# Attention and FFN on one Trainium2 core: chunks, fillers and split parts moved at the seams

## The chip, the core and the metric

The kernel runs on one core of a Trainium2 chip. The core has TensorE (PE, with its weight loads PEld), VectorE (DVE), ScalarE (ACT), GpSimd (POOL) and SyncE (SP), which issues most DMAs. The metric is the device time of one launch in microseconds (us). The kernel before takes 742.26 us, the median of three runs (741.28 to 743.70).

## What is computed

`x` has 1024 tokens of 256 numbers. A layer norm and an FFN add half their result to it, a layer norm and an attention add theirs, and a second layer norm with the same FFN adds half again:

```python
x = x + 0.5 * _L0_ffn_ref(_layernorm(x), router_w, router_bias, Wu, Wg, Wd, Su, Sg, Sd)
x = x + _L0_attn_ref(_layernorm(x), wq_sem, wk_sem, wq_geo, wk_geo, wv, wo, gate_logit)
x = x + 0.5 * _L0_ffn_ref(_layernorm(x), router_w, router_bias, Wu, Wg, Wd, Su, Sg, Sd)

# FFN: 16 experts, each token goes to the best 2 by logits + bias; one shared expert of 256
logits = flat @ router_w.T
out += combine[:, e] * ((silu(flat @ Wu[e]) * (flat @ Wg[e])) @ Wd[e])
# attention: 16 heads, causal, over 1024 tokens
scores = g * (qs @ ks.T) / 8 + (1 - g) * (rope(qg) @ rope(kg).T) / 8
out = (softmax(scores) @ v) @ wo
```

## The kernel before

Products that need full precision are split: ACT copies a value to `hi` (fp32r), DVE or POOL subtracts to get `lo`, and PE adds hi·hi, hi·lo and lo·hi, three matmuls for each product. Tokens are transposed on PE, so each norm ends with `turn` (PE), `high` (ACT) and `low` (DVE).

The program is three blocks of code with a barrier of all five engines between them: the first FFN (`ffn_phase`, names f1), the attention (`attention_phase`, names at; what it shares with the FFN ahead of it is in `Start`, names st), and the second FFN (f2, named f in the profile like the first). Inside a block each engine runs its instructions in the order in which they are written, held back by semaphores alone. Nothing else sets the order.

An FFN goes through these stages. The **head** norms the tokens and turns them; PE runs fillers (`keep_busy`, 128x512 bf16 products of ones that nobody reads) until the tokens are there. The **route** computes logits (L893, L898), takes the best two on DVE, ranks tokens on PE (`rank_tokens`, L933, L935), builds one-hot rows on DVE (`hot_rows`, L739) and inverts the slots on PE (L944). The result is `sources` (L789), the token numbers of 31 blocks of 128 rows, and `w_at` (L795), the expert of each block, which PE loads into registers (L958). The two halves of the shared expert run beside it: `up_gate` (PE), `silu_unit` and `high_unit` (ACT), `product` and `rest` (DVE), `project_down` (PE). The **blocks** follow: POOL gathers 128 tokens (L577), PE turns them (L969), multiplies by the expert's weights (L979), and so on for 31 blocks. The **tail** does the second half of the shared expert, and POOL gathers the results back (L594), 16 times; DVE adds them to `x` (L849, L852).

At the end of the first FFN each tile of `x` is normed as it is done, and the opening of the attention is started there. Its queries and keys come in eight chunks (`PRO_CHUNKS`): X chunks are the columns that get rotated (`rope`, six operations of 128x512), S chunks are not rotated; both in two halves of the tokens. Rotated columns are split and go to `all_qk` by eight DMAs for each half (`geo_move`, L227). The S chunks of the second half run after the barrier, in the banks M.

The attention then walks over eight groups of two heads. In a group each of 16 rows of tiles has scores (PE), a maximum (`lows`, DVE L1496), an exponential (`exps`, ACT L1369), transposes (PE L1637), and hi and lo parts (ACT L1378, DVE L1507). Beside them the table `BESIDE` places the X, S and V (value) chunks of the next or this group, the products with the values (PV) and the output projection (W). After the last group come one more product with values (`values_product`), the norm and turn of the first four tiles, and the last W chunks.

## Time and profile before

| What | us |
| --- | --- |
| Median of three runs | 742.26 |
| Lowest, highest | 741.28, 743.70 |
| The profiled execution | 743.03 |
| Its span in the trace | 741.3 |
| Busy: PE, DVE, ACT, POOL | 665.4, 483.8, 395.4, 287.8 |

The page gives busy times as shares of the span: PE 90%, DVE 65%, ACT 53%, POOL 39%. A busy PE also counts fillers and matmuls at half clock. The 1.7 us between span and time lie outside the trace.

In the trace the first FFN takes from 0 to about 138, the attention from 138.6 to about 631, and the second FFN the rest.

### The profile page before, as it was taken

Reading aid. Unit: us, or ns where it says so; the run is one execution under the profiler, and the core shown is the slowest. Engines: PE = TensorE matmul, PEld = TensorE weight load, DVE = VectorE, ACT = ScalarE, POOL = GpSimd, SP = SyncE. Lnnn points to the kernel's source line nnn. Section 1 sums busy time; section 2 is a strip of 40 time slices with the busy share of each in tenths; the row PEclk is TensorE's granted clock in tenths of the full one; section 3 lists DMA queues with packets and bytes.
Section 4 is the critical chain, followed back from the end, with each engine's and each line's share of the span. In section 5 each row is a group of like instructions: output and inputs, shape, how many; then the busy total and the mean of one; then the engine's idle time right before and its main releaser. Section 6 shows DMA issues by size and latency. Waiting matters only on the chain. (4 is left out here: it accounts for less than half of the span.)

```text
span 741.3 us, 11799 instructions
## 1 busy us (share of the span) xinstructions
PE 665.4 (90%) x3884; PEld 565.7 (76%) x3884; DVE 483.8 (65%) x1291; ACT 395.4 (53%) x884; POOL 287.8 (39%) x257
## 2 busy tenths in 40 slices
PE   8989977579999989989989999998998998879990
PEld 5768854468889879879878888987987987558870
DVE  5743368547857767785775775777678678853444
ACT  4154423457647656575674764756667564334430
POOL 1076356245324436435433432543643000056325
PEclk8799998789999999999999999999999999999995
DMA  8846631603033031130321303303113000856624
GB/s 288 317 111 174 122 96 55 156 29 72 19 83 71 1 101 42 31 100 2 72 58 42 72 6 95 72 1 100 27 46 71 2 0 30 284 196 168 143 93 142
DMA packets 36747, 66.50 MB, mean 90 GB/s; under 512 B 5904, under 2 KB 17040, under 8 KB 36560
## 3 DMA queue, kind: packets, MB, share of 16 engines
q1 hardware_dynamic: 32176, 53.42, 24.4%
q0 software_dynamic: 4512, 12.33, 7.4%
q8 instruction: 33, 0.54, 0.3%
q14 instruction: 26, 0.21, 0.1%
HBM read 37.68 MB, written 11.27 MB: 66 GB/s over the span
## 5 line engine op out<-in xcount | busy, mean ns | idle before, releaser
L1369 ACT ACTIVATE at_probs<-at_S,at_low 128x128 f32<-128x128 f32 (+7 forms) x128 | 95.3, 745 | 44.7 <-DVE at_low L1496 44.4
L1507 DVE TENSOR_TENSOR at_pt<-at_TR,at_pt 128x512 fp32r<-128x512 f32 (+1 forms) x192 | 100.7, 553 | 18.5 <-ACT at_pt L1378 16.0
L1496 DVE CUSTOM_DVE_ANT_0 at_S<-at_S,st_mask 128x128 f32<-128x128 f32 (+7 forms) x128 | 96.4, 753 | 10.2 <-PE at_S L1606 10.0
L1378 ACT ACTIVATE at_pt<-at_TR 128x512 fp32r<-128x512 f32 (+1 forms) x192 | 87.2, 490 | 22.0 <-PE at_TR L1637 21.5
L1637 PE MATMUL at_TR<-all_consts,at_probs 128*128 128x128 f32 x576 | 84.6, 275 | 13.1 <-DVE at_pt L1507 12.4
L577 POOL DMA_INDIRECT f_rows<-xn_dram,f_sources x62 | 59.6, 961 | 78.6 <-DVE f_sources L789 51.3
L1637 PEld LDWEIGHTS at_TR<-all_consts,at_probs 128*128 128x128 f32 x576 | 66.8, 141 | 22.9 <-issue 16.8
L211 POOL TENSOR_TENSOR st_rot<-st_rot,st_cs 128x512 f32<-128x512 f32 x15 | 19.2, 1282 | 157.0 <-ACT st_x L1392 152.6
L1604 PE MATMUL at_S<-all_qk 128*128 128x512 f32 (+1 forms) x192 | 72.1, 376 | 0.2 <-ACT at_probs L1369 0.2
L1604 PE MATMUL at_M<-at_pt,at_v 128*128 128x512 f32 x192 | 67.7, 353 | 0.9 <-DVE at_pt L1507 0.9
L1606 PE MATMUL at_S<-all_qk 128*128 128x512 f32 (+1 forms) x192 | 66.8, 348 | 0.0
L1332 POOL TENSOR_TENSOR st_rot<-st_rot 128x512 f32<-128x512 f32 x28 | 35.5, 1290 | 80.6 <-ACT st_rot L1411 80.6
L1605 PE MATMUL at_S<-all_qk 128*128 128x512 f32 (+1 forms) x192 | 66.7, 348 | 0.0
L1606 PE MATMUL at_M<-at_pt,at_v 128*128 128x512 f32 x192 | 66.7, 347 | 0.0
L1605 PE MATMUL at_M<-at_pt,at_v 128*128 128x512 f32 x192 | 66.4, 346 | 0.0
L979 PE MATMUL f_bank<-un_w_routed,f_xt 128*128 x248 | 64.0, 381 | 0.9 <-ACT f_xt L644 0.9
L816 DVE TENSOR_TENSOR f_b_hid<-f_bank,f_b_silu 128x128 f32<-128x128 f32 x62 | 18.1, 292 | 66.1 <-ACT f_b_silu L650 66.1
L1517 DVE SCALAR_TENSOR_TENSOR all_x<-at_M,at_inv,all_x 128x256 f32<-128x256 f32 x128 | 55.4, 476 | 3.9 <-PE at_M L1606 3.9
L1604 PE MATMUL at_M<-all_xh,st_wqk 128*128 128x512 f32 x112 | 47.3, 422 | 6.1 <-POOL st_wqk L1324 5.6
L1544 DVE TENSOR_TENSOR at_ot<-at_M,at_ot 128x512 fp32r<-128x512 f32 x31 | 21.4, 692 | 42.7 <-ACT at_ot L1425 42.7
L594 POOL DMA_INDIRECT f_rows<-y_dram,f_slots x32 | 30.9, 965 | 44.6 <-DMA y_dram<-f_rows 35.5
L979 PEld LDWEIGHTS f_bank<-un_w_routed,f_xt 128*128 128x128 f32 x248 | 42.4, 190 | 4.7 <-issue 1.4
(222 smaller groups left out, 1734.5 us busy)
## 6 DMA issues: line engine op xcount, KB each, us to landing
all_qk<-st_rot SPq DMA_DIRECT2D x120, 128.0 KB, 2.4
un_w_routed<-in_w_ffn SPq DMA_DIRECT2D x16, 768.0 KB, 11.3
y_dram<-f_rows SPq DMA_DIRECT2D x30, 256.0 KB, 2.5
st_raw_qk<-in_w_qk SPq DMA_DIRECT2D x9, 512.0 KB, 3.6
st_raw_vo<-in_w_v SPq DMA_DIRECT2D x8, 256.0 KB, 2.9
st_raw_vo<-in_w_o SPq DMA_DIRECT2D x8, 256.0 KB, 3.0
f_w_raw<-in_w_ffn SPq DMA_DIRECT2D x4, 384.0 KB, 5.1
xn_dram<-f_rows SPq DMA_DIRECT2D x3, 512.0 KB, 6.7
```

Of the source, the lines that this page charges most:

```text
L577: pool.indirect_dma_start(out=rows[:, j % SLOTS, :], out_offset=None, in_=xn_dram[:], in_offset=bass.IndirectOffsetOnAxis(ap=sources[:, j: ...
L979: last = pe.matmul(bank[:, 2 + j % 2, 0:2 * F], xt[:, j % 2, k * P:(k + 1) * P], w_routed[:, bass.ds(w_of[j] + 2 * k * F, 2 * F)], start=( ...
L1332: pool.tensor_tensor(rot[:, 2 * which, :], rot[:, 2 * which, :], rot[:, 2 * which + 1, :], ALU.subtract).then_inc(geo_lo, 1)
L1369: act.activation(probs_of(i, n), scores_of(i, n), ACT.Exp, bias=low[:, i % 4:i % 4 + 1], scale=-1.0, accum_out=total[:, i % 4:i % 4 + 1]). ...
L1378: act.activation(pt_cells(HI, i // QT, kt0, n, i % QT), TR[:, (BATCH[i] + c) % 2, 0:n, :], ACT.Copy)\
L1496: dve.tensor_tensor_reduce(scores_of(i, n), scores_of(i, n), mask[:, N - n:N], 1.0, 3.0e38, ALU.add, ALU.min, low[:, i % 4:i % 4 + 1]).the ...
L1507: dve.tensor_tensor(pt_cells(LO, i // QT, kt0, n, i % QT), TR[:, (BATCH[i] + c) % 2, 0:n, :], pt_cells(HI, i // QT, kt0, n, i % QT).bitcas ...
L1517: op = dve.scalar_tensor_tensor(at, M[:, bank, j * D:(j + 1) * D], inv_of(par, hh, i + j, 1), at, ALU.mult, ALU.add)
L1604: pe.matmul(out, left[0], right[0], start=start, stop=False)
L1605: pe.matmul(out, left[0], right[1], start=False, stop=False)
L1606: return pe.matmul(out, left[1], right[0], start=False, stop=stop)
L1637: last = pe.transpose(TR[:, (BATCH[i] + c) % 2, k, :], row[:, (kt0 + k) * P:(kt0 + k + 1) * P], ident[:])
```

## The change

There are five parts. Lines of the new code are about ten to thirty higher than those of before.

1. **Head of the first FFN.** The 24 fillers become 20, and three more after each of three marks of the norm on DVE (the sixth and eighth tile's statistics, then `veps`). `x` comes from an array laid out so that each of the four loads is contiguous.
2. **Route, both FFNs.** On DVE `product(0)` goes from ahead of the rank wait to behind the one-hot rows, and `rest`, `product(1)` and the copy of the logits go behind `sources`. ACT takes both `silu` units ahead of both `high` units. The fillers ahead of the inversion become 7 instead of 10. `project_down(1)` goes behind the register load and the first token block. The eight fillers ahead of the blocks go away.
3. **Tail of the first FFN and opening of the attention.** `add_shared(1)` moves from tile 2 to tile 4, the lows of the first half to tile 4. PE waits for the shared adds at tile 5 and no longer ahead of tile 0, and runs both S chunks there. The second half's `rope` on DVE, both `geo_low` of the first half on POOL and their DMAs move behind the barrier; the loads of the next weights move ahead of it, and so does the table load of the exponential. Behind the barrier the second S chunks go to the banks TR, and the first two V chunks go to two banks of S, both ahead of the first scores. PE's wait for POOL's zeros (`pt_zero`) moves behind the scores. The first group leaves V 0 and V 1 out of its table.
4. **End of the attention.** The last product with the values is made in the bank S 0 in two parts; 15 matmuls of 256 columns run ahead of the last tile's row, the rest behind it. The lows of the first half of the tokens move behind the barrier.
5. **Head of the second FFN.** ACT splits the first shared weights ahead of its `high` copies; PE takes the router product of the first half ahead of the turns; DVE does four lows instead of two.

The diff, cut to its core:

```diff
-BUSY_HEAD, BUSY_ROUTE, BUSY_GATHER, BUSY_TAIL, BUSY_HALF = 24, 10, 8, 5, 12
+BUSY_HEAD, BUSY_STATS, BUSY_ROUTE, BUSY_TAIL, BUSY_HALF = 20, 3, 7, 5, 12
...
+    def next_loads(self, sp):
+        w_qk, _, w_o, _, _ = self.from_dram
+        sp.wait_ge(self.wqk_lo, 1)
+        sp.dma_start(self.raw_qk[:], w_qk[1]).then_inc(self.qk_loaded, 16)
+        sp.wait_ge(self.wv_lo, 1)
+        sp.dma_start(self.raw_vo[:], w_o[0]).then_inc(self.o_loaded, 16)
...
             if start is not None:
+                pool.wait_ge(x_updated, NT)
                 start.rope(pool, 0)
-                for which in range(2):
-                    start.geo_low(pool, 0, which)
...
+                act.wait_ge(w_loaded[0], 16)
+                act.activation(w_hi[:, 0:WCOLS], w_raw[:, 0:WCOLS], ACT.Copy).then_inc(whi_ready, 1)
                 for b in range(KD, 2 * KD):
                     norm.high(act, b)
...
-                for b in range(KD, 2 * KD):
+                for b in range(2 * KD):
                     norm.low(dve, b)
...
-            product(0)
             dve.wait_ge(ranks_ready, 1)
...
-                    if t >= 1:
+                    if t >= 1 and t != 4:
                         start.norm.tile_scaled(dve, t - 1)
-                    if t == 5:
+                    if t == 3:
+                        start.norm.tile_scaled(dve, t)
+                    if t == 4:
                         for b in range(KD):
                             start.norm.low(dve, b)
...
-                start.rope(dve, 1)
...
+            if begun is None:
+                keep_busy(7, BUSY_HEAD)
+                pe.wait_ge(norm.stats_done, NT - 2)
+                keep_busy(7, BUSY_STATS)
+                pe.wait_ge(norm.stats_done, NT)
+                keep_busy(7, BUSY_STATS)
+                pe.wait_ge(norm.veps_ready, 1)
+                keep_busy(7, BUSY_STATS)
+            else:
+                keep_busy(7, BUSY_HALF)
...
-            project_down(1)
...
-            pe.wait_ge(sources_ready, 1)
             pe.wait_ge(prod_done, 2)
-            keep_busy(3, BUSY_GATHER)
...
-                pe.wait_ge(shared_added, 4)
                 for t in range(NT):
                     start.norm.turn(pe, t)
...
                     if t == 5:
-                        start.project(pe, ("S", 0, 0), chunk_bank(("S", 0, 0)))
-                start.project(pe, ("S", 1, 0), chunk_bank(("S", 1, 0)))
+                        pe.wait_ge(shared_added, 4)
+                        for is_k in range(2):
+                            start.project(pe, ("S", is_k, 0), chunk_bank(("S", is_k, 0)))
...
-            for which in range(2):
-                start.geo_low(dve, 1, which)
+            start.rope(dve, 1)
+            for is_k in range(2):
+                start.sem_low(dve, is_k, 1, TR[:, is_k, :, :].rearrange("p q n -> p (q n)"))
             lows((0, 0, 0))
...
-            pe.wait_ge(pt_zero, 4)
             for is_k in range(2):
-                pe.wait_ge(m_read, is_k + 1)
-                start.project(pe, ("S", is_k, 1), M[:, is_k, :])
+                start.project(pe, ("S", is_k, 1), TR[:, is_k, :, :].rearrange("p q n -> p (q n)"))
+            pe.wait_ge(wv_lo, 1)
+            for c in range(2):
+                project_values(c, S[:, 2 + c, :], None)
             for i in range(2):
                 scores((0, 0, i), 0, PRO_READS.index(("S", 1, 0)) + 1 if i == 0 else None)
+            pe.wait_ge(pt_zero, 4)
...
+                        if last and (hh, i) == (1, NT - 1):
+                            pe.wait_ge(pt_lo, batch_of(g, 1, NT - 2))
+                            last_values(range(QT + 1), 0, 2 * P)
...
-            for b in range(KD):
-                after.low(dve, b)
```

DVE in the route of each FFN, from the one-hot rows on, before (hid and hid_lo are `product` and `rest`):

```order
L739 TENSOR_TENSOR f_row_hot<-all_consts,f_row_of 128x512 x4
L716 TENSOR_TENSOR f_hid_lo<-f_hid,f_hid_hi 128x512
L785 COPY f_logit<-f_bank 128x128
L786 TENSOR_TENSOR f_logit<-f_bank,f_logit 128x128
L712 TENSOR_TENSOR f_hid<-f_bank,f_silu 128x512
L789 CAST f_sources<-f_bank 128x31
L791 TENSOR_TENSOR f_passed<-f_ends,all_consts 1x496
L716 TENSOR_TENSOR f_hid_lo<-f_hid,f_hid_hi 128x512
```

and now:

```order
L749 TENSOR_TENSOR f_row_hot<-all_consts,f_row_of 128x512 x4
L722 TENSOR_TENSOR f_hid<-f_bank,f_silu 128x512
L794 TENSOR_TENSOR f_passed<-f_ends,all_consts 1x496
L797 CAST f_sources<-f_bank 128x31
L726 TENSOR_TENSOR f_hid_lo<-f_hid,f_hid_hi 128x512
L722 TENSOR_TENSOR f_hid<-f_bank,f_silu 128x512
L800 TENSOR_REDUCE f_owner<-f_passed 1x31
L801 TENSOR_SCALAR f_w_at<-f_owner 1x31
```

The first `product` now stands behind the one-hot rows, and the first `rest`, the second `product` and the two logit operations stand behind `sources`.

PE between the shared expert and the blocks, before (f_rows is a block's tokens, f_w_at the experts):

```order
L925 MATMUL f_bank<-f_w_lo,f_hid_hi 128x256
L926 MATMUL f_bank<-f_w_hi,f_hid_lo 128x256
L958 TENSOR_LOAD f_w_at
L959 ISA x3
L875 MATMUL f_bank<-f_ones 128x512 x8
L969 MATMUL f_bank<-all_consts,f_rows 128x128 x4
L979 ISA
```

and now:

```order
L948 MATMUL f_bank<-f_w_lo,f_hid_hi 128x256
L949 MATMUL f_bank<-f_w_hi,f_hid_lo 128x256
L980 TENSOR_LOAD f_w_at
L981 ISA x3
L989 MATMUL f_bank<-all_consts,f_rows 128x128 x2
L947 MATMUL f_bank<-f_w_hi,f_hid_hi 128x256
L948 MATMUL f_bank<-f_w_lo,f_hid_hi 128x256
L949 MATMUL f_bank<-f_w_hi,f_hid_lo 128x256
```

The fillers are gone, the register load follows the first `project_down`, and the second stands between the first two token blocks.

POOL around the barrier ahead of the attention, before (st_rot is the first half's rotated columns, un_geo_buffers the second's):

```order
L218 TENSOR_TENSOR st_rot<-st_rot,st_x 128x512
L329 TENSOR_TENSOR st_rot<-st_rot 128x512 x2
L391 UNCONDITIONAL_BRANCH
L1320 UNCONDITIONAL_BRANCH
L1335 ISA
L1339 MEMSET at_pt 128x128 x4
L1324 TENSOR_TENSOR st_wqk<-st_raw_qk,st_wqk 128x1024
L211 TENSOR_TENSOR st_rot<-st_rot,st_cs 128x512
```

and now:

```order
L218 TENSOR_TENSOR st_rot<-st_rot,st_x 128x512
L400 UNCONDITIONAL_BRANCH
L1339 UNCONDITIONAL_BRANCH
L331 TENSOR_TENSOR st_rot<-st_rot 128x512 x2
L1356 ISA
L1360 MEMSET at_pt 128x128 x4
L331 TENSOR_TENSOR un_geo_buffers<-un_geo_buffers 128x512 x2
L1343 TENSOR_TENSOR st_wqk<-st_raw_qk,st_wqk 128x1024
```

Both halves' low parts stand behind the barrier, the second half's having come over from DVE, and the next group's weights are split behind them.

## Rows read from the trace of the kernel before

**Rows 1.** Timeline, PE, head: start us, busy us, line, operation, [idle before, releaser].

```profile
11.28 3.07 PE L189 MATMUL f_bank<-all_consts,f_rows 128*128 128x128 f32 x16 [2.42 <-DVE f_rows L182]
...
26.09 0.33 PE L933 MATMUL f_bank<-f_mask,f_before 128*128 128x128 bf16 x1
```

**Rows 2.** Windows, PE: stretch, us, busy (count), granted clock, DMA share, GB/s.

```profile
12.80:26.20 13.40, 13.40 (x53) 0.50 1.05 404
...
634.00:642.00 8.00, 8.00 (x56) 1.00 0.89 295
...
152.80:159.40 6.60, 5.95 (x15) 0.50 0.21 79
```

**Rows 3.** Timeline, DVE, routing of the first FFN; columns as in 1.

```profile
16.31 1.83 DVE L704 TENSOR_TENSOR f_w_lo<-f_w_raw,f_w_hi 128x768 fp32r<-128x768 f32 x2
21.08 0.29 DVE L744 TENSOR_TENSOR f_biased<-f_bank,f_bias_b 128x128 f32<-128x128 f32 x1 [2.94 <-PE f_bank L898]
...
24.51 0.29 DVE L758 TENSOR_TENSOR f_mask<-f_pick 128x128 bf16<-128x128 f32 x1
26.96 0.69 DVE L712 TENSOR_TENSOR f_hid<-f_bank,f_silu 128x512 f32<-128x512 f32 x1 [2.16 <-ACT f_silu L606]
...
33.73 0.69 DVE L716 TENSOR_TENSOR f_hid_lo<-f_hid,f_hid_hi 128x512 fp32r<-128x512 f32 x1
...
35.59 0.18 DVE L789 CAST f_sources<-f_bank 128x31 uint32<-128x31 f32 x1
```

**Rows 4.** Timeline, PE, ahead of the expert blocks, first FFN, then second.

```profile
41.88 1.89 PE L875 MATMUL f_bank<-f_ones 128*128 128x512 bf16 x8 [3.01 <-issue]
...
44.66 1.13 PE L979 MATMUL f_bank<-un_w_routed,f_xt 128*128 x4 [0.45 <-ACT f_xt L644]
...
657.99 3.48 PE L875 MATMUL f_bank<-f_ones 128*128 128x512 bf16 x8 [2.71 <-issue]
...
662.36 1.13 PE L979 MATMUL f_bank<-un_w_routed,f_xt 128*128 x4 [0.45 <-ACT f_xt L644]
```

**Rows 5.** Timeline, ACT, the same place, first FFN.

```profile
41.75 0.20 ACT L638 ACTIVATE f_warm<-f_bias_b 128x1 f32<-128x1 f32 x1
```

**Rows 6.** Timeline, PE, hand-over to attention and its opening.

```profile
139.75 0.80 PE L284 MATMUL at_M<-all_xh,st_wqk 128*128 128x512 f32 x1 [7.88 <-POOL at_pt L1339]
...
153.45 0.80 PE L1604 MATMUL at_M<-all_xh,st_wqk 128*128 128x512 f32 x1 [5.60 <-POOL st_wqk L1324]
...
159.16 0.55 PE L1604 MATMUL at_S<-all_qk 128*128 128x512 f32 x1
...
160.37 0.28 PE L1604 MATMUL at_M<-st_wv,all_xh 128*128 128x256 f32 x1
...
161.81 0.38 PE L1637 MATMUL at_TR<-all_consts,at_probs 128*128 128x128 f32 x2
```

**Rows 7.** Timeline, DVE, then SP's queue, POOL and ACT, the same stretch.

```profile
133.23 1.76 DVE L212 TENSOR_TENSOR un_geo_buffers<-un_geo_buffers,st_cs 128x512 f32<-128x512 f32 x1
...
136.96 0.69 DVE L218 TENSOR_TENSOR un_geo_buffers<-un_geo_buffers 128x512 f32<-128x512 f32 x1
...
132.61 5.24 SPq L227 DMA_DIRECT2D all_qk<-st_rot  x8
138.62 0.35 SPq L1280 DMA_DIRECT2D st_raw_qk<-in_w_qk  x1
...
151.05 2.34 POOL L1324 TENSOR_TENSOR st_wqk<-st_raw_qk,st_wqk 128x1024 fp32r<-128x1024 f32 x1 [11.36 <-ACT st_wqk L1431]
...
177.44 0.69 ACT L1392 ACTIVATE st_rot<-at_M,st_s_geo 128x512 f32<-128x512 f32 x1 [0.75 <-DMA all_qk<-st_rot]
```

**Rows 8.** The page, part 5 (busy, mean ns, idle before) and part 6 (us to landing).

```profile
L979 PE MATMUL f_bank<-un_w_routed,f_xt 128*128 x248 | 64.0, 381 | 0.9 <-ACT f_xt L644 0.9
...
all_qk<-st_rot SPq DMA_DIRECT2D x120, 128.0 KB, 2.4
```

**Rows 9.** Timeline, DVE, end of attention, its last operations.

```profile
630.01 1.28 DVE L201 TENSOR_TENSOR all_xl<-at_S,all_xh 128x512 fp32r<-128x512 f32 x2
```

157 lines of the change are left out of this document (93 added, 64 removed).

## The prediction, made before the changed kernel was run

> **What bounds the kernel now.** I read the page's busy times first: PE is busy for 90% of the span, nothing else for more than 65%. In the middle of the attention PE is the bound, and no part of the change takes matmuls out of seven of its eight groups. So I looked for stretches in which PE is idle or runs at half its clock, all of which lie at the seams. The PE timeline of the head shows fillers, then 2.42 us of nothing, then the turns [rows 1]; the windows show that the granted clock is then 0.50, which is 1.2 GHz, for 13.4 us on end [rows 2]. The same work in the second FFN, behind fillers that ran up to the turns, runs at 1.00 [rows 2]. Ahead of the expert blocks PE waits 3.01 and 2.71 us for its register load, and then runs eight fillers, 1.89 us at full and 3.48 us at half clock [rows 4]. At the attention's opening PE is idle for 7.88 us and again for 5.60 us [rows 6], each time with a stretch at half clock behind it, of which the second is in [rows 2]. At these places a chain through DVE, POOL, SP and the barrier is the bound.
>
> **Part 1, the head.** The fillers are five more in all, and the last nine stand in the old gap. They end ahead of the turns, whose pace is DVE's, so they cost nothing themselves. What they can bring is the clock. From the end of the turns (11.28 + 3.07 = 14.3) to the ranks at 26.09 PE does 32 router matmuls and 12 of 512 columns at half clock. At full clock the logits are there by about 17.6. DVE is busy with the low weights until 18.1, so its routing starts at 18.2 and not at 21.08: 2.9 us. The mask comes 3.7 us later, as now (21.08 to 24.80). PE then no longer sits in `up_gate(0)`, for which the ranks wait from 24.80 to 26.09: 1.3 us. DVE no longer waits for `silu` and does `product(0)` ahead of using the ranks (26.96 to 27.57, with the ranks there at 26.7): 0.8 us. Together 5.0 us [rows 1, 3]. If the clock stays low, only the 0.8 is left. I take 5.0, since fillers up to the turns are what the second FFN has.
>
> The Trainium skill bears on this, in "TensorE: Matmul & The Clock Gate", section "What's actually happening": the clock's default is the throttled one, and activity releases it. By that rule the added fillers help, and it speaks against the removal of the fillers ahead of the blocks, which is the second rival below. The trace agrees in that the 2.42 us of idleness at the head were followed by 0.50.
>
> **Part 2, the route.** Between the one-hot rows and `sources` stand 1.86 us of other work (33.73 to 35.59). Now `product(0)` (0.61) and the comparison for the experts (0.72) stand there, 1.33 us: 0.5 us won in each FFN. Behind `sources` the logits come about 1.25 us later than now, since two `rest` and a `product` go first; ACT, which makes the exponential, splits the attention's first weights and reloads its table, was done at 41.95, or 6.4 us behind `sources` [rows 3, 5], and is now done 7.6 us behind. The first block's matmul follows 0.6 us later, at 8.2 us behind `sources` where it was 9.07 (35.59 to 44.66). So the first FFN wins 0.9 us more there. **The first FFN gives 5.0 + 0.5 + 0.9 = 6.4 us**; bounds 2 and 7.
>
> In the second FFN ACT has less to do, and PE bounds: the register load follows `w_at`, which comes 1.15 us earlier with the route and the head together (parts 2 and 4), so it ends at 656.0 to 656.8 and not at 657.99. Then come a token block (0.2), `project_down(1)` (12 matmuls of 256 columns, 1.44 as for the value chunk from 160.37 to 161.81), and another token block (0.2), and the first expert matmul stands at about 657.9 where it was 662.36 [rows 4, 6].
>
> **Part 3, the opening.** The barrier fell when SP had issued the moves (132.61 + 5.24 = 137.85) and DVE had rotated (136.96 + 0.69); SP's next instruction is at 138.62, so the barrier itself costs 0.8. Both leave. What is last now is ACT's copy of the last X chunk: PE finished it at 139.75 - 7.88 = 131.87, I expect 0.2 later by the new order of DVE, and ACT needs 0.7: 132.8, next block at 133.6 [rows 6, 7]. The moved work then has to be done there. PE has cover for it: the S chunks (12 matmuls of 512 columns, 2.8 at full clock, since eight took 1.89 in [rows 4]) and the V chunks (2 x 1.44), until 139.4. POOL makes the first low parts (1.3 each), SP issues the moves from 135.0 to 140.3 and a move lands 2.4 us after its issue [rows 8], so the scores start at about 142.2: PE idles 2.8 us. DVE's rotation (4.2 us) meets POOL's lows: where that happened before, an operation took 1.76 us and not 0.69 [rows 7]. I allow 1.5 us for it, which leaves DVE just ahead of the second wait. POOL then does the second half's lows (until 143.2) and the low part of the weights (2.34), done at 145.5 and not at 153.4: the 5.60 us wait goes. The fifth row of scores, at 159.16 now, comes at about 149.0, limited alike by PE and by the second half's moves: 10.2 us. V 0 and V 1 are 2.9 us less in the first group, but there ACT's copy of the next X chunk already waits for a DMA at 177.44, at the end of a chain (copy, rotation, lows, moves) that starts at 159.16 and keeps its 18.3 us. So I count only 0.4 of the 2.9. **The opening gives 10.6 us**, bounds 7 and 13.
>
> The skill's "GPSIMD Engine Reference", section "1. Specifications", says that GpSimd shares its SBUF interfaces with VectorE and contends with VectorE instructions that have two SBUF inputs. The rotation is such work, and the 1.76 us agree.
>
> **Part 4 and 5, the end of the attention.** The lows (630.01, 1.28 us) leave the last engine ahead of the barrier. But 15 matmuls (1.8 us) now stand ahead of the last row's transposes, and DVE's norm waits for that row. I get the barrier 0.9 us earlier. Behind it two lows more fit into DVE's wait for the turns, but the router's first half delays the turns by half a us: the routing starts 0.5 earlier [rows 9]. **With the route and the blocks the second FFN starts its experts 4.5 us earlier** (662.36 to 657.9), bounds 2 and 5. Its tail is paced by POOL's gathers and keeps its length.
>
> **The clock afterwards.** Half clock cost 6.60 us in one stretch and 13.40 in another, and half of it is lost where PE bounds [rows 2]. Each idle gap that is left (3 us at both register loads, 2.8 us in the opening) can start such a stretch, now over real work. The register-load gaps gave one high and one low clock before [rows 4]. I charge 2.5 us, about the loss of two short stretches; bounds 0 and 8.
>
> **The sum.** The profiled execution took 743.0, its span 741.3 and 1.7 around it. 743.0 - 6.4 - 10.6 - 4.5 + 2.5 = 724.0. The median lies 0.8 below that execution, so the time is 723.3, say 723.5.
>
> **Rivals.** (a) All the terms hold and no gap costs clock: 721. For it: the gaps are shorter than 7.88. Against it: 2.71 us were enough once. (b) The clock is low where the fillers were meant to hold it. At the head the turns and 32 small matmuls follow for 6 us with no dense work; if it drops there, the first FFN gives 2 to 4 and not 6.4. If both block loops start at half clock too, another 3: 728 to 730. For it: [rows 2], the same stretch now. (c) The opening swaps one wait for another: POOL is the single queue for both halves' lows and the weights, and SP for 16 moves at 0.65 us each. If the moves of the second half, and ACT's place in line behind them, put the fifth row of scores at 152 or later and the rotation chain stalls ACT in the first group, the opening gives 4 to 6 us: 729. (d) Slower: without fillers the expert loops never get their full clock. The experts' up and gate matmuls alone are busy 64.0 us over the 62 blocks of both loops [rows 8]; at half clock they need as much again, 1.0 us a block, and the transposes and the down product about half of that. A gain of 19 is gone after some 13 blocks in all, and both loops at half clock give about 810, one 760. Against it: a loop keeps PE busy without a gap, which is when the clock came back behind 159.40 [rows 2]. (e) It does not do what it says, a new order hidden behind the same chain: 742; the two long idle gaps speak against that.
>
> **The chances.** Forecast (719.5 to 727) 0.52; (a), below that, 0.12; (b) 0.18; (c) 0.13; (d) 0.03; (e) 0.02. The range from 717.5 to 731 holds forecast, most of (a) and most of (b) and (c). About 0.3% is what a measurement of this kernel can tell from no change: faster 0.95, the same 0.02, slower 0.03.
>
> **What would show it.** In the new trace: the granted clock from 12.8 on stays 1.00 and the routing starts near 18; the first expert matmul near 38.3; the attention's block starts near 127.4 (133.6 less 6.4), the wait for the weights' low part is gone, the fifth row of scores comes 15.4 us after that block's start, not 20.5 (138.62 to 159.16); no PE filler and no half clock at the second FFN's blocks. It is wrong if the clock is 0.50 at the router, if PE's idle time in the opening is over 5 us, or if the groups in the middle change their length.

## The result, and the profile after

The changed kernel takes 737.34 us, the median of 12 runs (734.61 to 739.86), where the kernel before takes 740.98 in the same group (737.36 to 746.26): ratio 0.9953, 95% interval 0.9932 to 0.9973. In a second group of runs (below) the unedited changed kernel took 735.42 against 740.74: 0.9919, 0.9890 to 0.9947. So it is faster by 4 to 5 us. I had predicted 723.5 and a range of 717.5 to 731; the time lies above the range, and the gain that I forecast, 19 us, was four to five times too much.

The profiled execution of the changed kernel took 734.61 (span 732.9), the lowest of its 12 times; the profiled one of the kernel before took 743.03 (span 741.3), above its median. The 8.4 us between the two profiles are more than there is between the medians, and this turned out to be half of the story: most of the difference between the two profiles' heads was one execution's, and not the change's. The timeline of PE in the first FFN, ahead of the blocks, of the changed kernel (start us, busy us, line, operation, idle before and releaser); [rows 1, 4] are the same places before:

```profile
10.35 1.91 PE L189 MATMUL f_bank<-all_consts,f_rows 128*128 128x128 f32 x16
...
34.62 0.66 PE L989 MATMUL f_bank<-all_consts,f_rows 128*128 128x128 f32 x2 [3.34 <-DMA f_rows<-xn_dram,f_sources]
...
37.92 1.03 PE L999 MATMUL f_bank<-un_w_routed,f_xt 128*128 x4
...
41.98 0.30 PE L1009 MATMUL f_bank<-all_consts,f_b_hid 128*128 128x128 f32 x1 [1.94 <-DVE f_b_hid L825]
```

The turns run at full pace and the first expert matmul stands at 37.92, 6.7 us ahead of [rows 4]; I had said 38.3. Behind it is a wait that was not there before: PE's first `hidden_back` (L1009, the transpose of an expert block's product) waits 1.94 us for DVE. On DVE the route stands as follows, against [rows 3]:

```profile
16.47 0.29 DVE L754 TENSOR_TENSOR f_biased<-f_bank,f_bias_b 128x128 f32<-128x128 f32 x1 [0.20 <-PE f_bank L921]
...
19.89 0.29 DVE L768 TENSOR_TENSOR f_mask<-f_pick 128x128 bf16<-128x128 f32 x1
...
28.64 0.19 DVE L797 CAST f_sources<-f_bank 128x31 uint32<-128x31 f32 x1
...
37.88 1.29 DVE L733 SCALAR_TENSOR_TENSOR all_x<-f_bank,all_x 128x512 f32<-128x512 f32 x2 [5.28 <-PE f_bank L949]
```

DVE sits 5.28 us in front of `add_shared(0)` (L733), which needs the second shared down-projection; that projection now stands behind the first token block. Behind it on DVE come the mixing weights and the gate, and only then the first expert product.

The windows of PE (stretch, us, busy, granted clock, DMA share, GB/s) show half clock, 1.2 GHz, in stretches of 3.2 to 6.6 us, where [rows 2] had one of 13.4 and one of 6.6:

```profile
12.80:17.20 4.40, 4.40 (x36) 1.00 1.05 394
17.40:20.60 3.20, 3.20 (x9) 0.50 1.04 415
31.00:37.60 6.60, 3.26 (x16) 0.50 0.52 164
...
116.40:123.00 6.60, 5.53 (x14) 0.50 0.00 0
...
645.40:652.00 6.60, 3.67 (x18) 0.50 0.41 119
```

The first and the last of the long stretches lie over the wait for the gather and `project_down(1)`; the expert matmuls behind them (37.92, 652.38) run at full clock.

At the hand-over to the attention (POOL, then ACT, the answers to [rows 7]) and in its opening (PE, [rows 6]):

```profile
124.13 1.29 POOL L211 TENSOR_TENSOR st_rot<-st_rot,st_cs 128x512 f32<-128x512 f32 x1 [9.60 <-ACT st_x L294]
...
130.61 1.28 POOL L218 TENSOR_TENSOR st_rot<-st_rot,st_x 128x512 f32<-128x512 f32 x1
136.09 2.97 POOL L331 TENSOR_TENSOR st_rot<-st_rot 128x512 f32<-128x512 f32 x2 [4.20 <-POOLq L400]
...
134.01 0.69 ACT L294 ACTIVATE un_geo_buffers<-f_bank,st_s_geo 128x512 f32<-128x512 f32 x1 [1.44 <-PE f_bank L288]
...
129.37 0.50 PE L286 MATMUL f_bank<-all_xh,st_wqk 128*128 128x512 f32 x1 [2.01 <-DVE all_xl L201]
...
136.10 0.48 PE L286 MATMUL at_TR<-all_xh,st_wqk 128*128 128x512 f32 x1 [2.13 <-PEq L400]
...
144.56 0.36 PE L1633 MATMUL at_S<-all_qk 128*128 128x256 f32 x1 [1.00 <-DMA all_qk<-st_rot]
...
153.38 0.47 PE L1633 MATMUL at_S<-all_qk 128*128 128x512 f32 x1
```

The attention's block starts at 136.1, 2.5 us earlier than before and 8.7 later than the 127.4 that I gave. The two long idle times of [rows 6] are gone. The fifth row of scores comes 17.3 us behind the block's start (20.5 before, 15.4 predicted). In the second FFN no filler stands at the blocks, the first expert matmul is at 652.38 and not at 662.36, and the same wait for DVE follows:

```profile
649.12 0.66 PE L989 MATMUL f_bank<-all_consts,f_rows 128*128 128x128 f32 x2 [2.93 <-DMA f_rows<-xn_dram,f_sources]
...
652.38 1.03 PE L999 MATMUL f_bank<-un_w_routed,f_xt 128*128 x4
...
655.69 0.30 PE L1009 MATMUL f_bank<-all_consts,f_b_hid 128*128 128x128 f32 x1 [1.20 <-DVE f_b_hid L825]
```

### The profile page after: what moved, and what is told of

Read it like the earlier page. It is cut to its first block and busy times, and to the rows that moved or that the text cites. A ratio compares the mean times of both kernels' runs of the same rounds, so it can differ in the third digit from the quotient of the medians.

```text
span 732.9 us, 11791 instructions
## 1 busy us (share of the span) xinstructions
PE 661.1 (90%) x3882; PEld 564.6 (77%) x3882; DVE 482.9 (66%) x1289; ACT 394.7 (54%) x884; POOL 290.7 (40%) x259
## 5 line engine op out<-in xcount | busy, mean ns | idle before, releaser
L1534 DVE TENSOR_TENSOR at_pt<-at_TR,at_pt 128x512 fp32r<-128x512 f32 (+1 forms) x192 | 100.5, 551 | 21.7 <-ACT at_pt L1401 19.3
L1666 PE MATMUL at_TR<-all_consts,at_probs 128*128 128x128 f32 x576 | 84.4, 274 | 13.4 <-DVE at_pt L1534 8.5
L211 POOL TENSOR_TENSOR st_rot<-st_rot,st_cs 128x512 f32<-128x512 f32 x15 | 19.3, 1286 | 158.8 <-ACT st_x L1415 149.2
L1633 PE MATMUL at_M<-at_pt,at_v 128*128 128x512 f32 (+2 forms) x184 | 64.7, 352 | 0.8 <-DVE at_v L1566 0.8
L1635 PE MATMUL at_M<-at_pt,at_v 128*128 128x512 f32 (+2 forms) x184 | 63.6, 346 | 0.0
L1634 PE MATMUL at_M<-at_pt,at_v 128*128 128x512 f32 (+2 forms) x184 | 63.5, 345 | 0.0
```

The lines of the kernel that those rows point to most:

```text
L1534: dve.tensor_tensor(pt_cells(LO, i // QT, kt0, n, i % QT), TR[:, (BATCH[i] + c) % 2, 0:n, :], pt_cells(HI, i // QT, kt0, n, i % QT).bitcas ...
L1633: pe.matmul(out, left[0], right[0], start=start, stop=False)
L1634: pe.matmul(out, left[0], right[1], start=False, stop=False)
L1635: return pe.matmul(out, left[1], right[0], start=False, stop=stop)
L1666: last = pe.transpose(TR[:, (BATCH[i] + c) % 2, k, :], row[:, (kt0 + k) * P:(kt0 + k + 1) * P], ident[:])
```

## The experiments

The runs stand in four groups; a group shares its runs of the kernel before, and times of different groups are best compared by their ratios to it. What they test, each with theories of its own: was the gain that I expected never there, or was it given back in places that I had not priced? First group: the control, and three single edits of the changed kernel.

**The control.**

> The changed kernel once more, unedited, as the control of this group. In its first profile the landmarks stand ahead of the kernel before by 6.7 us at the first expert matmul of the first FFN (37.92 against 44.66), 4.6 us at the third of the shared chunks (90.65 against 95.25), 2.5 us at the start of the attention's block (136.08 against 138.62), 5.8 us at the fifth row of scores, 10.0 us at the first expert matmul of the second FFN and 8.4 us at the end. Theory A (the gain at the median is less than 8.4 because half-clock stretches fall on different work in each execution): the ratio to before is again 0.993 to 0.997, the half-clock stretches of this profile stand at other places than 30.9 to 37.6, 109.5 to 112.9, 116.3 to 123.1, 129.9 to 133.3, 136.7 to 140.1 and 147.0 to 150.5, and the losses at the landmarks move with them. Theory B (the losses are fixed waits): the same stretches and landmarks within 0.5 us.

735.42 us (734.99 to 736.11, 7 runs), ratio 0.9919, a little below the stated 0.993. Theory A in the main. The first FFN repeats to 0.1 us (first expert matmul 37.99, gathers back from 94.37). Other places do not: the rotation chunks ran at half clock for 3.3 and not 6.7 us and the attention's block starts at 134.05, but then the opening's S chunks are at half clock (133.2 to 140.1), and the fifth row comes at 154.25, 20.2 us behind the block. What the tail won by the clock the opening lost. The idle time ahead of the block goes with that loss: PE had stood still for 3.67 us when this block began, 2.13 us in the first profile. Over all fourteen profiles with the new opening, the first S chunk behind the barrier began at half clock in the five with 2.34 to 4.80 us of idle PE ahead of it (0.77 us for its first matmul; fifth row 18.1 to 20.2 us behind the block) and at full clock in the nine with 1.04 to 2.13 us (0.47; 16.8 to 17.8 us). POOL, ACT and PE in this execution's opening:

```profile
144.07 2.52 POOL L331 TENSOR_TENSOR un_geo_buffers<-un_geo_buffers 128x512 f32<-128x512 f32 x2 [6.46 <-ACT un_geo_buffers L326]
146.54 2.35 POOL L1343 TENSOR_TENSOR st_wqk<-st_raw_qk,st_wqk 128x1024 fp32r<-128x1024 f32 x1
...
143.36 1.15 ACT L326 ACTIVATE un_geo_buffers<-un_geo_buffers 128x512 fp32r<-128x512 f32 x2
...
148.95 0.79 PE L1633 MATMUL at_M<-all_xh,st_wqk 128*128 128x512 f32 x1 [2.07 <-POOL st_wqk L1343]
```

So the wait for the weights' low part, which I had called gone, can still appear (2.07 us).

**DVE's order at the blocks.**

```diff
-            add_shared(0)
             dve.wait_ge(exp_ready, 1)
...
             if start is not None:
                 start.gates(dve)
+            add_shared(0)
```

> The changed kernel with the addition of the first shared half on VectorE put behind the mixing weights and the gate steps instead of ahead of them. In the changed kernel DVE waits 5.28 us for project_down(1), adds (1.20 us), does that chain until 41.56 and only then the first expert product, for which PE is idle 1.94 us in the first FFN and 1.20 us in the second. Theory A (DVE's queue is the new wait at the blocks): the chain falls into the 5.28 us of idle time, both PE waits go to under 0.3 us, and the time falls by 1.5 to 3.1 us against the changed kernel, 734.2 to 735.8. Theory B (the wait is hidden by something later, the tail paced by DMA or POOL): the waits go, the time stays within 0.7 us of the changed kernel.

734.05 (732.95 to 735.89, 6 runs), 1.4 us under the control, with ranges that overlap. The wait is gone in both FFNs' PE timelines, and the stretch from the second FFN's first expert matmul to the end is 79.6 us, where the changed kernel has 80.5 and 81.5. In this profile the first expert matmuls themselves came later (39.07 and 654.32, against 37.99 and 652.06). By the medians the effect is not separated from none.

**The shared projection back ahead of the register load.**

```diff
             project_down(0)
+            project_down(1)
...
-                if i == -2:
-                    project_down(1)
```

> The changed kernel with the second shared down-projection ahead of the register load again, where the kernel before has it, and no filler. In the changed kernel this projection stands behind the first token block and took 2.7 us at half clock (34.93 to 37.6 and 649.4 to 652.1) where 1.4 is full clock, and DVE's chain waits for it. Theory A (moving it behind the load cost more than it hid): it takes 1.4 us at full clock, in 31.5 to 33.0; the load then ends near 35.7, the first expert matmul stands 0.5 to 1.5 us earlier than 37.92, and the DVE wait is gone since its chain starts near 33; 2 to 3.5 us a FFN, 4 to 7 in all, 730 to 733. Theory B (the register load, 2.7 us of idle PE behind the projection, is the bound and the place of the projection is neutral): the first expert matmul within 0.5 us, gain only that of the DVE wait, 1 to 3 us in all.

731.14 (728.64 to 732.66, 6 runs), 4.3 us under the control, ranges apart. Theory A holds in the time. PE, ahead of the first blocks:

```profile
35.35 0.94 PE L990 MATMUL f_bank<-all_consts,f_rows 128*128 128x128 f32 x4 [1.91 <-DMA f_rows<-xn_dram,f_sources]
36.42 2.07 PE L1000 MATMUL f_bank<-un_w_routed,f_xt 128*128 x4
```

The projection now covers part of the wait for the gather (1.91 us left of 3.34), and DVE adds at 33.48 where it added at 37.88, so that its chain is done in time and PE no longer waits for it. The first expert matmul comes 1.6 us earlier here, although it runs at half clock, but 1.0 of that was there at the turns (9.35 against 10.31), and in two later runs with the same edit (e11, e15) it stood at 37.74 and 38.51. What repeats is the loop behind it: 79.3 us from the second FFN's first expert matmul to the end, 79.6 in both later runs. One of the change's own moves was a loss.

**Order in the tail, first try.**

On PE the two X chunks of the first half stand ahead of `turn(4)`, not behind it, and on ACT:

```diff
                     start.norm.tile_root(act, t)
-                    if t == 5:
-                        for which in range(2):
-                            start.geo_out(act, 0, which, chunk_bank(("X", 0, which)))
+                for which in range(2):
+                    start.geo_out(act, 0, which, chunk_bank(("X", 0, which)))
```

> The changed kernel with two edits in the tail of the first FFN: PE projects the first two rotation chunks ahead of the turn of token tile 4, not behind it, and ScalarE makes the square roots of tiles 6 and 7 ahead of the copies of these chunks, not behind them. In the changed kernel's profile the turn waits until 117.47 for DVE's tile 4 while the low parts that the chunks need are there at 115.1; the chunks then run 117.81 to 123.2 at half clock (5.3 us, 2.9 at full), the root of tile 6 comes at 123.88 though its input was there at 119.04+0.15, and the second half's chunks start at 129.37. Theory A (order and clock in the tail took the lead of 4.6 us down to 2.5): the chunks start near 115.3, the PE gap of 3.23 us is gone, the rotation on POOL starts near 121.5 and not 124.13, the second half's chunks near 126.5, the attention's block near 132 to 133.5; the time falls by 2 to 4.5 us, 733 to 735.5. Theory B (something else paces, DVE's tile sums or the gathers): the attention's block within 1 us of 136.08, time unchanged within 0.7 us.

736.51 (733.71 to 738.02, 8 runs): nothing gained, theory B. The chunks did start earlier, but ACT's copies of them now waited for the root of tile 7, and the block started at 135.82, 40.0 us behind the first gather. Across all profiles with the new opening one number did not move: the block starts 4.20 us behind the end of POOL's last rotation step.

Second group: the change in two halves, and two more edits.

> The kernel before with every part of the change but the opening: the new head, the route, the blocks, the last product and the second FFN's head are in, while the moves and low parts of the first half, the rotation of the second, the shared add, the tail's order and the attention's first group stay as they were. It tells what the opening is worth inside the whole. My prediction took 10.6 us for it. Theory A (the opening gives next to nothing, since what leaves the tail is given back by the tail's new order and by ScalarE's place in line in the opening): 735 to 738, within 1.5 us of the changed kernel's 735.4 in the last group; the gathers back start near 94.3, the attention's block near 134, and the fifth row of scores 20 us behind that. Theory B (the opening does give its 5 to 10 us and other parts cost them): 740 to 746.

> The kernel before with the opening alone. Theory A: 738 to 742, nothing that can be told from the kernel before, 740.7; the tail from the first gather to the attention's block is 39.7 us as in the kernel before, though the moves and the rotation have left it, since turn 7 comes about 30.5 us behind the first gather and not 27.4; from the block to the fifth row of scores 17 to 20 us. Theory B (the opening gives 5 to 10 us by itself and the head spoils it): 731 to 736.

Without the opening 738.51 (ratio 0.9962, 0.9935 to 0.9989), the opening alone 738.58 (0.9968, 0.9937 to 0.9998, so only just clear of no change): each is worth some 2.3 us, and together they make the 4 to 5 of the whole. The first lies between its two theories, just above A's 738: the opening gives more than next to nothing, and far less than 10.6. The second is within theory A's range. Where the gains lie is told by the stretch from the fifth row of scores to the second FFN's fillers: 472.6 to 472.8 us in three profiles of the kernel before, 471.2 in either half alone (154.56 to 625.78, and 153.05 to 624.20), 470.0 in the whole. Each half wins 1.4 to 1.6 us of it. Without the opening some 1.1 of it lies behind the last exponential (16.1 us from there to the fillers, 17.2 before), where the new last product and the fewer lows are; with the opening alone about 1 lies between PE's fifth row and its exponential (2.3 us, 3.1 to 3.3 before), where the value chunks stood. That these edits are the cause is read from the places and was not tested edit by edit.

**ACT's place in line in the opening.**

```diff
+            for which in range(2):
+                start.geo_high(act, 1, which)
             for c in range(2):
                 act.wait_ge(m_ready, PRO_CHUNKS.index(("V", c)) + 1)
...
-            for which in range(2):
-                start.geo_high(act, 1, which)
```

> The changed kernel with one edit in the attention's opening: ScalarE copies the second half's rotated rows ahead of the two value chunks, not behind them. In the control's profile DVE has turned them at 138.2 and 140.2, ScalarE copies them at 143.36 behind the second value chunk (142.74), POOL's low parts run 144.07 to 146.6, SP issues their moves 145.38 to 150.5, and POOL's low part of the weights ends at 148.9, for which PE is idle 2.07 us. Theory A (ScalarE's place in line is the wait that took the place of the old one): the copies come 2.5 to 3 us earlier, the moves from 142.4, the wait for the weights' low part goes, the fifth row of scores comes 2.5 to 4 us earlier relative to the block's start (20.2 us in the control); the time falls by 2 to 4 us, 731.5 to 733.5. Theory B (PE's amount of work and its half clock bound the opening): the waits on POOL go but the fifth row and the time stay within 1 us.

735.16 (733.62 to 736.97), ratio 0.9928: as the control. PE's wait for the weights' low part is not in its profile and the fifth row comes 16.8 us behind the block, as in the first profile of the changed kernel (17.3), which also began its block at full clock; the time is what it was. Theory B in the time.

**Order in the tail, second try.**

As e4_tail, and on PE both S chunks behind `turn(7)`; on ACT:

```diff
+                for b in range(KD, 2 * KD):
+                    start.norm.high(act, b)
                 act.activation(start.warm[:], start.s_sem[:, 0:1], ACT.Exp)
                 start.sem_high(act, 0, 0, chunk_bank(("S", 0, 0)))
-                for b in range(KD, 2 * KD):
-                    start.norm.high(act, b)
```

> The changed kernel with four places in the first FFN's tail put differently. PE: the first two rotation chunks ahead of the turn of tile 4, both S chunks behind the turn of tile 7. ScalarE: the roots of tiles 6 and 7 ahead of the copies of the chunks; the second half's high parts ahead of the table load and the S copy, where the kernel before has them. The last group's edit had the first and the third of these, and gave nothing: its chunks started 0.8 us earlier and its roots were in time, but the high parts came at 126.63 behind the table load (1.28) and the S copy (1.36), though the last turns were at 123.92. Theory A (this order is where the tail lost the 5 us that the moved barrier work should have freed): turn 7 near 122, high parts 122.5, the second half's chunks near 125, the attention's block 35 to 37 us behind the first gather and not 39.7; the time falls by 2.5 to 5 us, 730.5 to 733. Theory B (DVE's sums, which end 24.4 us behind the first gather and not 22.9, or a half clock on the chunks bound it): block within 1.5 us of 39.7, time within 1.5 us.

736.54 (734.95 to 738.79), ratio 0.9943. PE was done with all chunks at 130.1, 3.9 us earlier than in the changed kernel's first profile, and then idle for 4.80 us: the block started at 134.89, once more 4.20 us behind POOL (130.69). Theory A of this run falls. The numbers are theory B's, but its reasons are not what the trace shows: with PE idle, what stands ahead of the barrier is POOL. That was argued here, and the next group tested it.

Third group (the kernel before takes 742.21 in it), made from that reading. e9 has PE's X chunks ahead of `turn(4)` and ACT as in the changed kernel. e10 is e8_tail2 with the rotation on DVE:

```diff
-                pool.wait_ge(x_updated, NT)
-                start.rope(pool, 0)
...
                 start.norm.tile_scaled(dve, NT - 1)
+                start.rope(dve, 0)
```

> The changed kernel with one edit: PE projects the first two rotation chunks ahead of the turn of tile 4. In seven profiles of kernels with the new opening the attention's block starts 4.20 us behind the end of POOL's last rotation step, whatever PE, DVE and ScalarE did (130.69 to 134.89, 129.86 to 134.06, 131.89 to 136.09), and the rotation takes 7.76 us from its first step, which follows ScalarE's copy of the second chunk. So theory A (POOL's rotation and the 4.20 us behind it are the path to the barrier): the two runs that put the roots ahead of those copies delayed the very step that counts. With the copies in the changed kernel's place and the chunks 2 us earlier, the rotation starts 24.5 to 26 us behind the first gather and not 27.7, the block follows 12.0 us behind that, 36.5 to 38 us behind the first gather and not 39.7; the time falls by 1.5 to 3 us, 732.5 to 734. Theory B (the 39.7 us belong to DVE and PE): block at 39.7 again, time within 1 us of 735.4.

> The kernel of e8_tail2 with one edit more: the first half's rotation runs on VectorE behind the scaling of tile 7, not on POOL, so POOL's last work in the tail is the last gather's issue near 115. It takes 4.2 us there (six steps of 0.69) and not 7.76. Theory A (the barrier waits for POOL's end and 4.20 us more): the block starts 1 to 1.5 us behind ScalarE's last copy, 36 to 37.5 us behind the first gather and not 39.8, since the second half's low parts and chunks come 2.3 us later than in e8_tail2 (chunks done near 130) and nothing else is left; time 2 to 4 us under e8_tail2's 736.5. Theory B (the 4.20 us are the barrier's own, behind whichever engine is last): the block starts 4.2 us behind ScalarE's last copy, about 134.5, and the time stays within 1 us.

e9: 732.71 (730.41 to 735.02), ratio 0.9874. e10: 732.23 (730.71 to 733.59), 0.9864, where e8 had 0.9943. Both theories A hold in kind, e10's with a gain (4.3 us) and a block (37.7 us behind the first gather) just outside their ranges. e9's interval (0.9842 to 0.9907) still touches the control's; e10's (0.9833 to 0.9896) and e8's (0.9915 to 0.9970) are apart. In e9 the rotation starts 25.5 us behind the first gather and the block is at 131.08, 37.5 behind it. What releases it there is the last of DVE's sums, by the `pool.wait_ge(x_updated, NT)` that the change itself put ahead of it, less than 0.1 us behind ACT's copy:

```profile
119.14 1.29 POOL L211 TENSOR_TENSOR st_rot<-st_rot,st_cs 128x512 f32<-128x512 f32 x1 [5.60 <-DVE all_x L860]
```

POOL and ACT at e10's hand-over:

```profile
133.07 2.99 POOL L331 TENSOR_TENSOR st_rot<-st_rot 128x512 f32<-128x512 f32 x2 [17.51 <-POOLq L400]
...
132.08 0.69 ACT L294 ACTIVATE un_geo_buffers<-f_bank,st_s_geo 128x512 f32<-128x512 f32 x1 [0.71 <-PE f_bank L288]
133.05 0.63 ACT L326 ACTIVATE st_rot<-st_rot 128x512 fp32r<-128x512 f32 x1 [0.29 <-PEq L400]
```

With no work on POOL at the end, the barrier falls 0.29 us behind ACT's last copy. e8 and e10 differ in nothing but the rotation's engine, so the 4.20 us go with POOL's work and are not the barrier's own. Of e10's gain 2.1 us lie ahead of the block and 1.9 between it and the fifth row, which now begins at full clock (17.4 us, 19.3 in e8).

> e10_rope_dve and e3_pd1_back together. e3_pd1_back gave 4.3 us against the control of its group. Theory A: the two add, since one lies ahead of the expert blocks and the other behind them: 2 to 4 us under e3_pd1_back's 731.1, 727 to 729. Theory B (the second edit's place is covered by something else): 730 to 732.

727.45 (726.12 to 729.34, 6 runs), ratio 0.9794, 0.9764 to 0.9824: the two gains add, 4.8 us on top of e10 in the same group. This version beats both kernels, by about 15 us against the one before.

> The kernel before once more, unedited, for a second profile. The prediction priced the head at 5.0 us from one profile in which PE's fillers ended at 8.85, the turns began at 11.28 behind 2.42 us of nothing, and the clock was 0.50 from 12.8 to 26.4. The opening-only kernel has the same head, and its profile shows the turns at 9.90 behind 0.64 us, the clock at 1.00 until 16.8, and the first expert matmul at 39.8, not 44.66. Theory A (that stretch belongs to one execution, not to the code, so most of the 5.0 us was never there to be won): this profile's half clock begins elsewhere than at 12.8 or is short, and the first expert matmul stands between 39.5 and 43. Theory B (the kernel before has it as a rule and the other profile is the exception): turns near 11.3, clock 0.50 from 12.8 to about 26, first expert matmul within 0.5 us of 44.66.

741.88, one run. Theory A. Its head, timeline and windows:

```profile
10.24 2.60 PE L189 MATMUL f_bank<-all_consts,f_rows 128*128 128x128 f32 x16 [0.77 <-DVE f_rows L182]
...
40.05 1.70 PE L979 MATMUL f_bank<-un_w_routed,f_xt 128*128 x4 [0.24 <-ACT f_xt L644]
```

```profile
12.80:17.20 4.40, 4.40 (x37) 1.00 1.04 401
17.40:20.80 3.40, 3.40 (x9) 0.50 1.06 409
```

The same kernel, and neither the 2.42 us gap of [rows 1] nor the 13.4 us at half clock of [rows 2]. The first expert matmul is at 40.05, 4.6 us earlier than in [rows 4]. Most of what I had priced as the head's fault was one execution.

Fourth group, on what was still open.

e13 undoes the head alone (and the layout in which x is loaded), e14 puts the fillers back at the blocks:

```diff
-                keep_busy(7, BUSY_HEAD)
-                pe.wait_ge(norm.stats_done, NT - 2)
-                keep_busy(7, BUSY_STATS)
...
+            keep_busy(7, BUSY_HEAD if begun is None else BUSY_HALF)
```

```diff
             pe.wait_ge(prod_done, 2)
+            keep_busy(3, 8)
```

> The changed kernel with the head's part undone alone: 24 fillers in a row and x loaded in the old layout; VectorE's route, the blocks, the opening and the rest as changed. My prediction gave this part 5.0 us. Theory A (both heads mostly run at full clock until 17; only the first profile of the kernel before had the clock at 0.50 from 12.8): time within 1.5 us of the changed kernel's 735.4 to 737.3, turns near 10.0 to 10.3, first expert matmul within 1 us of 37.9. Theory B (the fillers hold the clock and the head won 5 us): turns near 11.3, clock 0.50 from about 13, first expert matmul near 42, time 739 to 742.

737.40 (733.48 to 740.74), ratio 0.9963, 0.9937 to 0.9989. Theory A mostly: its first expert matmul is at 39.25, 1.3 us later than with the new head. The gap ahead of the turns was there (2.30 us) and half clock too, over the turns from 10.9 to 14.3 and again from 17.8 to 21.2 (where the new head has it too, 17.2 to 20.7), but not for 13.4 us on end. Five profiles have the old head: behind gaps of 2.42 and 2.30 us PE fell to half clock at the turns, behind 0.64, 0.77 and 1.25 it did not. So the step from gap to clock fits these five, and what did not repeat is the gap and the length of what follows. By the medians the head is worth between nothing and 3 us.

> The changed kernel with eight fillers between the register load and the first token block again, as in the kernel before. Theory A (without them the clock falls over the second shared down-projection and the first expert blocks, from 30.9 to 37.6 and from 645.3 to 652.1 in the profile, and that costs as much as the fillers did): the fillers take 1.9 us at full and 3.5 at half clock in each FFN, the time stays within 1.5 us of the changed kernel. Theory B (fillers are pure cost): 2 to 5 us slower, 738 to 742. Theory C (the loss of clock is the larger): 1.5 to 4 us faster, 731.5 to 734.

741.74 (738.60 to 745.05), ratio 1.0013, 0.9985 to 1.0041. Theory B: taking these fillers away is worth 4 to 6 us (741.7 against 737.3 and 735.4 in the earlier groups, and 737.4 for e13 in this one), as much as the whole change. PE, both FFNs:

```profile
34.29 3.19 PE L884 MATMUL f_bank<-f_ones 128*128 128x512 bf16 x8 [2.79 <-issue]
...
39.20 1.03 PE L1000 MATMUL f_bank<-un_w_routed,f_xt 128*128 x4
```

```profile
651.37 3.56 PE L884 MATMUL f_bank<-f_ones 128*128 128x512 bf16 x8 [3.07 <-issue]
```

The fillers stood largely at half clock themselves (3.19 and 3.56 us, 1.89 at full), and they did not protect what follows: the clock fell again from 43.8 to 47.1, over expert blocks.

> e11_rope_dve_pd1 and e7_open_act together. In e7 the wait for the weights' low part was gone from its profile but the time did not move against the control; in e11's profile that wait is not there either, and the row of scores behind it waits 2.56 us for the first half's moves instead. Theory A (ScalarE's place in line is not on the path while the first half's moves or PE's half clock come last): 726.5 to 728.5, as e11. Theory B (it counts once the tail is short): 1 to 3 us faster, 724.5 to 726.5.

727.59 (724.74 to 729.30), ratio 0.9818, 0.9784 to 0.9852: as e11. ACT's place in line is not on the path there either; Theory A.

> The kernel before, unedited, for a third profile. Theory A (as e12_before_again): turns near 10, clock at 1.00 until about 17, first expert matmul 39.5 to 41, and the whole of the first FFN 2 us or less behind the changed kernel's, so that of the difference at the end more than half comes in behind the last group of the attention. Theory B: turns near 11.3, clock 0.50 from 12.8, first expert matmul near 44.7.

739.91, span 738.1. Theory A: turns at 10.15, half clock from 16.4 to 19.6, first expert matmul at 40.94, gathers back from 95.19, 0.8 us behind the changed kernel's.

## Why the prediction was wrong, by its own steps

With three profiles of the kernel before and two of the changed one the time can be put in its stretches. "Typical" is the mean of the second and third profile (spans 740.1 and 738.1), "changed" the mean of its two (732.9 and 733.6); us.

| Stretch | first profile before | typical before | changed | change to typical | predicted |
|---|---|---|---|---|---|
| start to first gather back | 98.9 | 95.0 | 94.3 | -0.7 | -6.4 |
| to the attention's block | 39.7 | 40.4 | 40.7 | +0.3 | -5.0 |
| to the fifth row of scores | 20.5 | 18.6 | 18.8 | +0.1 | -5.2 |
| to the second FFN's fillers | 472.8 | 472.6 | 470.1 | -2.5 | -1.3 |
| to its first expert matmul | 30.4 | 32.9 | 28.3 | -4.5 | -3.6 |
| to the end | 78.9 | 79.6 | 81.0 | +1.4 | 0 |

The predicted column adds up to -21.5, and the +2.5 for the clock had no place of its own.

**Part 1, the head, 5.0 us: wrong.** The step "the same work runs at half clock for 13.4 us" took [rows 1, 2] as a property of the code. In the second and third profile of the same kernel the clock is 1.00 and 0.98 from 12.8 to about 16.4, with 3.2 to 3.4 us at half clock behind it, and undoing the part costs 0 to 3 us. That the first expert matmul came within 0.4 us of my number was luck: against the first profile the routing started 4.6 us earlier (16.47) and not 2.9, since DVE's low weights came earlier too (14.45, before 16.31), `sources` stood at 28.64 and not at 30.1 (35.59 less 5.5), and from there to the first expert matmul it was 9.28 us and not 8.2. Nor did the clock stay at 1.00: it fell at 17.2, behind the 32 router matmuls, as rival (b) has it, but over `up_gate(0)`, and the ranks waited 0.4 us for that. The Trainium skill's "TensorE: Matmul & The Clock Gate", section "What's actually happening", says that the moment at which the clock changes is not tied to the kernel's start and differs from run to run. The three heads of one kernel agree that it differs, with half clock from 12.8, 17.2 and 16.4 us.

**Part 2, the route: mechanism right up to `sources`, and a term missed behind it.** `sources` came earlier as said. ACT was done 7.5 us behind it (7.6 said), but the first expert matmul did not follow 0.6 us later: PE waited 3.34 us for the gather and then ran `project_down(1)` at half clock, 2.7 us, for which I had priced nothing in the first FFN. And the move put `add_shared(0)`, the mixing weights and the gate ahead of the first expert product on DVE: 1.94 us of idle PE in the first FFN and 1.20 in the second. I had named no queue behind that wait. Against the typical profiles the first expert matmul stands 2.5 us earlier (37.95, before 40.5), and at the first gather back 0.7 of that is left. Undone, this one move gives 4.3 us, and 4.8 on top of e10.

**Part 3, the opening, 10.6 us: wrong, and the largest miss.** Two steps failed. The first is "the barrier itself costs 0.8" and "what is last now is ACT's copy of the last X chunk". [rows 7] could be read so, since SP's last move ended 0.77 us ahead of the barrier. But POOL's last step, a row of the same profile that stands in none of my groups of rows, ended at 134.44, 4.18 ahead of it:

```profile
133.18 1.26 POOL L329 TENSOR_TENSOR st_rot<-st_rot 128x512 f32<-128x512 f32 x1 [0.60 <-ACT st_rot L324]
```

That was the wait that stayed. The rotation stayed on POOL in the tail, 7.76 us from ACT's copy of the second chunk to its end, and 4.20 more. The second is "I expect 0.2 later by the new order of DVE". Counted from the first gather, PE finished the last X chunk at 33.0, 33.2 and 32.9 us in the three profiles before, and at 39.7 and 36.0 in the changed kernel; the rotation, whose first row before was

```profile
123.57 1.28 POOL L211 TENSOR_TENSOR st_rot<-st_rot,st_cs 128x512 f32<-128x512 f32 x1 [4.37 <-ACT st_x L292]
```

began at 24.7, 26.2 and 24.6 us, and now at 29.8 and 27.7. The new order did that. On DVE the shared addition moved behind a tile whose gather it then waits for (1.20 us), and the lows of the first half now stand ahead of the scaling of tile 4: that scaling comes 21.8 us behind the first gather in the control and came 19.0 to 19.1 us behind it before. PE's first X chunks stand behind the turn of this tile, as they did, and it waits 4.30 us for DVE in the control. e9, which puts them ahead of that turn, has the rotation back at 25.5. So the two low parts (some 3.1 us) left POOL's end, its rotation began about as much later, and the block did not move. Had ACT's copy been last, the block would have come 0.29 us behind it, by e10: an estimate of 135.0 in the first profile and 131.4 in the control, where it was 136.1 and 134.05. So POOL holds 1.1 and 2.6 us of what is missing, and the late chunks the rest.

Behind the barrier I had the right parts with the wrong size: 17.3 and 20.2 us and not 15.4, the larger one at half clock. The rival (c) stands nearest: the fifth row is at 153.4 and 154.3, and ACT's place in line and POOL's single queue behind it are both in the control's profile, but e7 shows that mending ACT's order alone wins nothing. The conflict of DVE's rotation with POOL's lows took 1.82 and 1.76 us for operations of 0.69, 2.2 us in all, where I had allowed 1.5.

One thing held: the chain from the fifth row to ACT's next X copy was to keep its 18.3 us, and it is 18.0 (153.38 to 171.41).

**Parts 4 and 5 and the second FFN, 4.5 us: the mechanism right.** The stretch behind its first fillers gave 4.5 against the typical profiles (2.1 against the first, in which they ran at full clock; in the others they took 4.2 us and not 2.76), and the end of the attention 1.1 where I had 0.9. Those first fillers ran at full clock in every profile with this part. e14 names the largest part: the fillers at the blocks. At the value chunks, by their place, some 1 us was won and not 0.4. The +1.4 of the last stretch is the wait for DVE: without it e2, e3, e11 and e15 take 79.3 to 79.6 us there, as the typical profile does.

**The clock, +2.5: not shown.** No run separates this term. The mean granted clock of the whole execution did not move (0.962 and 0.961 in the two first profiles), and stretches of 6.6 us at half clock are in both. The fillers that I had thought might be missed were themselves the loss. The page of the Trainium skill named above also says, in the same section, that activity is what releases the clock; by that rule their removal is a risk. The trace agrees that PE is at half clock ahead of the blocks without them (31.0 to 37.6 and 645.4 to 652.0), but the fillers did not hold it either: at ten such places in five profiles they took 1.89 to 3.56 us, more than the 1.89 of full clock at seven of them.

What stays open: why the block waits 4.20 us behind POOL and only 0.29 behind ACT (the first was seen in all eleven profiles of the new opening with the rotation on POOL, the second in all three with it on DVE; the cause was not tested), and what e11's remaining 2.56 us of waiting for the first half's moves would bring.

## What to carry to other kernels

Take two or three profiles of a kernel before pricing a stretch at half clock or a gap at the start: if a stretch stands elsewhere in the next execution, its price is a mean over executions and not the number in the row. Before work is moved away from a barrier, follow each engine's last instruction back from it, the slow one too; an engine whose end lies 4 us ahead can be what holds it. A filler is worth its own time only where a run without it is slower, and a wait that is moved has to be priced with all that is queued behind it.

## What the runs showed of the hardware

- The barrier fell 4.20 us behind POOL's last elementwise step in eleven profiles with the rotation on POOL (131.89 to 136.09, 129.86 to 134.06, 130.69 to 134.89) and 0.29 us behind ACT's last copy in the three where POOL's last work was a gather issued 17 to 18 us earlier. With the old opening it fell 4.17 to 4.25 us behind POOL's last step, in four profiles.
- Behind a wait of 2.34 to 4.80 us PE went on at half clock in five profiles of the new opening, behind one of 1.04 to 2.13 us at full clock in nine.
- A DVE operation of 128x512 with two SBUF inputs took 1.76 to 1.82 us beside POOL's low parts and 0.69 without.
- One kernel's head ran 13.4 us at half clock in one execution and some 3.3 us in two others; its first expert matmul stood at 44.66, 40.05 and 40.94. Its runs spread over 10 us (736.5 to 746.95 in 35), those of e11 over 3.
